# A sparse-graph layer with layer norm: all eleven tiles of A turned and copied in two parts, and another deal of the second product's pairs

### What does this kernel compute?

```python
# x: (1354, 128) f32, A: (1354, 1354) f32 of zeros and ones, W1..W3: (128, 128) f32
A2 = A @ A
A3 = A2 @ A
f1 = A @ x @ W1
f2 = A2 @ x @ W2
f3 = A3 @ x @ W3
y = x + (f1 + f2 + f3) / 3.0
out = (y - mean(y)) / sqrt(var(y) + 1e-5)      # along the last axis
```

### What was edited?

`store_at`, the copy of a whole tile, goes; every tile is turned in two parts (blocks 0 to 5 and 6 to 10) and copied in the same two parts, each with its own step of the semaphore, and TensorE waits for a part when it comes to its first block. Before, only tiles 0 and 1 were handled so. The pairs of the second product dealt out behind tile t of the first were at most six, and four from tile 7 on; now they are 3, 5, 7, 8, 8, 6, 6, 6 behind tiles 2 to 9 (before: 3, 5, 6, 6, 6, 4, 4, 4).

```diff
-SPLIT = 2
@@
-        SPARE = 6
+        FILL = {2: 3, 3: 5, 4: 7, 5: 8, 6: 8, 7: 6, 8: 6, 9: 6}
@@
-            left = SPARE - 2 * (t >= OPEN - 1)
+            left = FILL.get(t, 0)
@@
-            return t + 1 + (len(HALVES) - 1) * min(t + 1, SPLIT)
+            return len(HALVES) * (t + 1)
@@
-            def store_at(t):
-
-                act.wait_ge(at_turned, steps(t))
-                nc.scalar.activation(a_t[:, t, :, :], a_turned[:, t % NT, :, :], ACT.Copy).then_inc(at_ready, 1)
-
@@
-            assert LEAD == SPLIT
-            for t in range(SPLIT):
+            for t in range(LEAD):
                 for k in range(len(HALVES)):
                     store_part(t, k)
                     load_right(t + AHEAD_RIGHT, k)
@@
                 if n + LEAD < T:
-                    store_at(n + LEAD)
+                    for k in range(len(HALVES)):
+                        store_part(n + LEAD, k)
@@
-                if t < SPLIT:
-                    for a, b in HALVES:
-                        nc.vector.transpose(a_turned[:, t % NT, a:b, :].rearrange("p s (h r) -> p h s r", r=Q),
-                                            a_nat[:, t, :, a * Q:b * Q].rearrange("p h (s c) -> p h s c", c=Q)
-                                            ).then_inc(at_turned, 1)
-                    return
-                nc.vector.transpose(a_turned[:, t % NT, :, :].rearrange("p s (h r) -> p h s r", r=Q),
-                                    a_nat[:, t, :, :].rearrange("p h (s c) -> p h s c", c=Q)).then_inc(at_turned, 1)
+                for a, b in HALVES:
+                    nc.vector.transpose(a_turned[:, t % NT, a:b, :].rearrange("p s (h r) -> p h s r", r=Q),
+                                        a_nat[:, t, :, a * Q:b * Q].rearrange("p h (s c) -> p h s c", c=Q)
+                                        ).then_inc(at_turned, 1)
@@
-                if p == 0 and s1 > 0 and t >= SPLIT:
-                    pe.wait_ge(at_ready, steps(t))
                 for s in range(max(s0, 0), s1):
                     for k, (a, b) in enumerate(HALVES):
-                        if p == 0 and t < SPLIT and s == a:
+                        if p == 0 and s == a:
                             pe.wait_ge(at_ready, steps(t) - len(HALVES) + k + 1)
```

### Where does the old version spend its time?

How to read it: one execution, slowest core, us unless ns; L and a number is a source line. 1 busy time by engine, 2 the same in 40 slices (tenths; PEclk the granted TensorE clock), 3 DMA queues, 4 the chain that set the end, 5 groups by cost and what they waited for, 6 DMA issues and landing times.

```text
span 64.8 us, 1314 instructions
## 1 busy us (share of the span) xinstructions
PE 58.3 (90%) x452; PEld 53.9 (83%) x452; DVE 51.0 (79%) x116; ACT 37.2 (57%) x75; POOL 22.8 (35%) x46
## 2 busy tenths in 40 slices
PE   2999999999999999999999999999999999999000
PEld 0335897999899999999999999999999999899000
DVE  3750949999999799999776968399978788878930
ACT  0620068485888958888923999289956861221200
POOL 4703002900221122221250102877403557646630
PEclk9999999999999999999999999999999999999995
DMA  0799999999999999100000000000000000330704
GB/s 0 238 267 294 326 364 322 373 373 333 332 379 373 374 372 340 36 0 10 0 5 0 0 0 0 0 0 0 10 0 0 0 0 4 77 81 0 172 15 95
DMA packets 9403, 9.01 MB, mean 139 GB/s; under 512 B 1128, under 2 KB 9364, under 8 KB 9396
## 3 DMA queue, kind: packets, MB, share of 16 engines
q1 hardware_dynamic: 4596, 4.51, 22.4%
q10 hardware_dynamic: 4544, 4.20, 20.7%
q0 software_dynamic: 256, 0.21, 1.1%
HBM read 8.22 MB, written 0.69 MB: 138 GB/s over the span
## 4 chain that ended last, share of the span: by engine, by line
PE 58%; DVE 22%; ACT 7%; issue 5%; POOL 2%; POOLq 1%
PE bank L606 46%; PE bank L557 7%; DVE a_turned L412 5%; DVE stats L484 4%; ACT std L366 4%; DVE y_sb L479 3%; DVE moments L488 3%; DVE a_turned L416 2%; DVE rstd L459 2%; PE bank L566 2%; ACT a_t L301 2%; PE bank L592 2%; PE bank L573 2%; DVE v_even L422 1%; POOL y_sb L289 1%
## 5 line engine op out<-in xcount | busy, mean ns | idle before, releaser
L606 PE MATMUL bank<-v_even,a_t 128*128 128x256 f32 x242 | 31.9, 286 | 0.4 <-ACT a_t L307 0.3
L606 PEld LDWEIGHTS bank<-v_even,a_t 128*128 128x128 f32 x242 | 29.8, 191 | 1.2 <-ACT a_t L307 0.5
L606 PE MATMUL bank<-v_odd,a_t 128*128 128x256 f32 x121 | 16.6, 285 | 0.0
L606 PEld LDWEIGHTS bank<-v_odd,a_t 128*128 128x128 f32 x121 | 15.3, 192 | 0.0
L416 DVE STREAM_TRANSPOSE a_turned<-a_nat 128x1408 f32<-128x1408 f32 x9 | 14.6, 1625 | 0.4 <-DMA a_nat<-in_adj_dram 0.4
L301 ACT ACTIVATE a_t<-a_turned 128x1408 fp32r<-128x1408 f32 x9 | 12.4, 1381 | 3.5 <-DVE a_turned L416 3.5
L285 POOL TENSOR_TENSOR v_odd<-u_sb,v_odd 128x128 fp32r<-128x128 f32 x11 | 5.1, 462 | 17.9 <-ACT v_odd L349 17.9
L440 DVE TENSOR_REDUCE u_sb<-bank 128x128 f32<-128x256 f32 x22 | 8.5, 407 | 3.5 <-PE bank L606 3.5
L289 POOL TENSOR_SCALAR y_sb<-y_sb,moments,rstd 128x128 f32<-128x128 f32 x9 | 7.1, 794 | 6.6 <-DVE rstd L459 6.6
L314 ACT ACTIVATE low_out<-a_nat 128x704 bf16<-128x704 uint16 x12 | 9.4, 782 | 0.2
L445 DVE TENSOR_REDUCE low_sum<-a_nat 128x1 f32<-128x704 uint16 x10 | 8.4, 876 | 0.0
(11 more groups left out here) (37 smaller groups left out, 39.4 us busy)
## 6 DMA issues: line engine op xcount, KB each, us to landing
a_nat<-in_adj_dram SPq DMA_DIRECT2D x18, 176.0 KB, 8.8
a_nat<-in_adj_dram ACTq DMA_DIRECT2D x9, 176.0 KB, 8.2
a_nat<-in_adj_dram ACTq DMA_DIRECT2D x9, 149.0 KB, 9.4
a_nat<-in_adj_dram SPq DMA_DIRECT2D x4, 132.0 KB, 11.3
x_sb<-in_x_dram SPq DMA_DIRECT2D x2, 176.0 KB, 3.3
a_nat<-in_adj_dram ACTq DMA_DIRECT2D x2, 132.0 KB, 7.5
out_dram<-y_sb SPq DMA_DIRECT2D x4, 64.0 KB, 1.7
out_dram<-y_sb ACTq DMA_DIRECT2D x4, 64.0 KB, 1.9
```

The source lines that it names most:

```text
L606: mm = nc.tensor.matmul(ps, a_t[:, t, s, :], v[p][:, s, :, :].rearrange("p h f -> p (h f)"), start=(p == 2 and s == 0), stop=(s == T - 1), ...
```

### What were the times without the change?

| | before |
|---|---|
| median of 3 runs | 66.56 us (66.55 to 66.83) |
| the profiled execution, its own time | 66.58 us |
| its span in the trace | 64.8 us |
| PE busy | 58.3 us, 90% |
| DVE busy | 51.0 us, 79% |
| ACT busy | 37.2 us, 57% |
| POOL busy | 22.8 us, 35% |
| granted TensorE clock, mean | 0.989 |

### Faster or slower?

New time over old: 0.9926, so faster.

| | before | changed |
|---|---|---|
| median | 66.78 us (66.42 to 67.11, 20 runs) | 66.28 us (65.84 to 66.73 in 19 runs, and one of 75.22) |
| ratio to before | | 0.9926, interval 0.9904 to 0.9948 |
| the profiled execution, its own time | 66.58 us | 66.28 us |
| its span | 64.8 us | 64.5 us |
| tile 0's first weight load | 11.47 us | 11.71 us |

The kernel is 0.5 us faster.

A forecast was written before the change was run, and what follows sets the result against it. TensorE was taken to bound the stretch changed, its pairs 120 ns apart. Gaps of 0.36 + 0.59 us, less some 0.15 that stays, gave 0.8 us gained: 65.75 us, range 65.4 to 66.5.

The forecast's parts named there:

- the gaps lie behind the stores and that the split closes them: First product: TensorE waits where a tile's store ends just before its matmuls; about 0.9 us of gaps, removed by the split.
- The size of the other gaps: First 96 pairs of TensorE's chain: 12.11 us, 0.59 us above 96 x 0.12, counted as gaps.
- an allowance of 0.15 for gaps that stay: Deduction from the gaps ahead of TensorE's tiles, 0.36 + 0.59 us: some 0.15 us would remain.
- TensorE alone leads there, so its gain arrives whole: Third product's first tile, done at 47.77: only TensorE leads to the closing VectorE and ScalarE chain, so 0.8 us arrives.
- The way to the slower side: First product ends 0.4 us later, low-word checks push second product's factors beyond third's start, split adds 0.2 per tile; 67.1 us.
- the slack of the factors: Second product's factors ahead of the third product: some 0.7 us of slack kept after the change.
- The added work on VectorE and ScalarE: Per tile, turn grows from 1.62 to 1.69 us, store from 1.38 to 1.56; both engines stay below TensorE's 2.28.
- the deal is needed to cover tile 6: First product, tile 6, whose turn waited 0.42 us for its DMA: the new deal covers it and changes no total.

### Why was the prediction right in its direction and too large in its size?

The forecast was 0.8 us (65.75 against 66.56); the measured outcome is 0.5 us (ratio 0.9926, 0.9904 to 0.9948). Its main cause is the split: by it TensorE no longer waits for the whole turn and the whole copy of a tile that it has caught up with. With the split alone, and the pairs dealt as before, TensorE reached the third product 0.68 us earlier and the kernel took 65.86 us against 66.72 (ratio 0.9845); with the new deal alone it took 66.66 us (ratio 0.9985, 0.9952 to 1.0018, indistinguishable from no change). Of the 0.68 us, the deal gives back some 0.15. Times called "from tile 0" below are counted from tile 0's first weight load.

- **That the gaps lie behind the stores and that the split closes them: right.** Forecast were 0.36 us ahead of tile 2; the starts of the weight loads show 1.49 us before and 1.13 after between the loads with x and that tile. No gap was left at tiles 2 to 10.
- **The size of the other gaps: the mis-sized term.** The prediction took 12.11 us for 96 pairs in the chain, less 96 x 0.12, and had 0.59 us. The loads show 11.83 us for those pairs (from 16.90 to 28.73), so the gaps are 0.31. The other 0.28 us isn't a gap: the first piece of a run of pairs in the chain starts at the start of a record and the next piece at the end of one (286 ns records, 120 ns apart), and it holds the depth of the pipeline. So 0.36 + 0.31 = 0.67 us was to be had, and 0.68 was measured; the forecast had 0.95, less an allowance of 0.15 for gaps that stay. None of those stayed, so the allowance hid half of the mistake by luck.
- **"TensorE alone leads there, so its gain arrives whole": this step failed.** It held for the kernel before and no longer after: of the 0.68 us at the start of the third product, 0.53 arrived at its first sum. The deal moves eleven pairs ahead of the end of the first product, so that this product, counted from tile 0, ends some 0.6 us later (0.4 was forecast, with gaps taken as too long), while the third product starts 0.68 us earlier. What stands between the two is ScalarE's five checks of A's low words. They take 4.5 us (36.19 to 40.72), not five times 0.78, as each also reads its accumulator (0.19 us). The second product's factor words follow them through a queue on GpSimd, and the low word of that product's tile 9, which the third product needs for its tenth pair and which had 0.48 us to spare, comes 0.10 us late; TensorE is held 0.16 us.
- **The way to the slower side named this mechanism and gave it too little weight.** The way was that the first product ends later and the checks behind it push the second product's factors beyond the third product's need, to 67.1 us. The prediction put the slack of the factors at 0.7 us after the change. It was 0.48 before the change and 0.10 below zero after. With two of ScalarE's checks moved ahead of the end of the first product, and nothing else altered, the hold was gone and the first sum of the third product came at 35.62 us from tile 0, against 35.77.
- **The added work on VectorE and ScalarE: right.** Forecast were 1.69 and 1.56 us per tile. A turn in two parts took 1.67 to 1.70 us from the start of the first part to the end of the second. The copy took less than forecast, 1.47 us (at tile 0 from 10.81 to 12.28): 1.56 is the sum of two records, 0.84 and 0.72, that overlap. VectorE went from turn to turn in 1.92 us, short of TensorE's 2.28, and from tile 2 on TensorE never waits for them in the first product. That the deal is needed to cover tile 6, whose turn had waited for its DMA, was not so: with the split alone no gap was left there either. What the deal brought by itself, 0.15 us at the third product's start, was lost again at its tenth pair.
- **What the prediction didn't see: the gaps don't add.** Each is there because TensorE has caught up with VectorE and ScalarE. With tile 2 alone in two parts the kernel didn't change (ratio 1.0021, 0.9979 to 1.0063), and the wait ahead of tile 3 grew from 0.19 to 0.61 us. By this the gain needs the shorter way at every tile up to the last one that TensorE catches up with; no run shows how many tiles that is.

Open stays why the kernel with the split alone gains 0.9 us by its median, 1.0 by its ratio, where the traces show 0.7. A candidate is the moment at which tile 0 begins. The five executions in its ratio had spans of 63.7 to 64.2 us; if they too took 35.62 + 17.00 us from tile 0 on, tile 0 began at 11.1 to 11.6 us in them. By the same estimate it began at 11.4 to 12.0 in the kernel before, whose spans were 64.7 to 65.3 us less 53.30. None of these five was traced, so it isn't shown, nor why that moment moves. Open stays too how much of the differences between the three best kernels is real: the split alone (65.86 us, ratio 0.9845), the changed kernel with two of ScalarE's checks moved ahead (65.93, 0.9886, on another chip) and with two of VectorE's moved ahead (66.08, 0.9895) have intervals that overlap.

### What carries over to other kernels?

Measure gaps of a pipelined engine by the starts of its instructions, in a stretch whose ends are both starts; a piece of the chain of waits can hold the pipeline's depth. Where an engine trails its supplier tile by tile, shorten the supply of every tile it catches up with, as the first alone only moves the wait. And when work is moved ahead of a point, look at what is queued behind that point on the other engines and count its slack against the new, earlier need; when the chain then names a culprit, take it away once, because an equally long path may stand beside it.

### What did the runs show of the hardware?

A copy with an accumulator on ScalarE is two records: 0.78 us for the copy of 704 columns and 0.19 for reading the accumulator, so that a series of them runs at about 0.91 us each (five in 4.5 us). Turning a tile in two parts took VectorE 1.70 us where one turn took 1.62, and copying it in two parts took ScalarE 1.47 where one copy took 1.38 (the two records, 0.84 and 0.72 us, overlap): some 0.08 us each for an extra instruction.
